# Gnn layer stack on one core: long scans and quarter table reads, and another order of TensorE's products in the edge stage

## The chip, the cores and the metric

The kernel runs on one core of one Trainium2 chip. The metric is the device time of one execution in microseconds, smaller being better, of which the median of several runs is given. All timed runs of a kernel compute the same outputs from the same inputs.

## What is computed

Inputs are 6250 nodes with 64 features (`x`), 200,000 edges (`src`, `dst`, sorted by `dst`) and three arrays of 64 features per edge. Four graph layers follow each other, each added to its input and layer-normalized:

```python
# layer 0: attention over the edges that end in one node
src_h = h[src]
se = concatenate([src_h, eh]); msg = leaky_relu(se @ W_msg); k = se @ W_k
q = concatenate([qrh, qeh]) @ W_q / 8
att = sum(q * k)
e = exp(att - segment_max(att, dst)[dst])
agg = segment_sum(e[:, None] * msg, dst) / segment_sum(e, dst)
hn = leaky_relu(agg @ W_out) + h          # then a norm; h itself where a node has no edge
# layer 1: three normalized hops, layer 2: one, layer 3: mean over sources and targets
x = segment_sum(deg_inv[row] * x[col], row)   # and the like
```

`dst` is 6250 times the square of a uniform number, so low nodes have many edges and high ones few. Layers 1 to 3 only need, for each pair of nodes, how many edges join them. The kernel counts that once as a 6272 x 6272 matrix of small integers and then runs the hops as dense products.

## The kernel before, in words

**Edge stage** (242 to 3044 us of the span). The edges lie as 125 rows of 1600 columns; a group is 8 columns (1000 edges), so there are 200 groups (`GROUPS`), in rings of four buffers. For each group:

- SP loads the edge features `kf` (two halves of the columns, in the lower and the upper 64 partitions) and `qf` (128 partitions) and stores the messages of an earlier group.
- POOL copies the group's source numbers to `gidx` (L445) and issues eight indirect DMAs (L447), each of which gathers 125 rows of the table of node projections. It can run up to three groups ahead of VectorE (the wait in front of L445).
- TensorE (`edge_group` under the tensor block) makes, for each of the 8 columns, a key product (L1247: 64 partitions of `kf` with `w_edge`, 128 values out, key and message together) and a query product (L1248: 128 partitions of `qf` with `wq`, 64 values out). They alternate key, query, key, query. The first four columns (half 0) are in the lower 64 partitions of `kf` and in PSUM banks 4 and 5, the last four (half 1) in the upper 64 and in banks 6 and 7. An f32 product is two weight loads and two matmuls in the trace. After each half `edge_mm` is raised, and one `meet` runs: eight f16 products (L1267) of one-hot matrices that VectorE made, which count edges between windows of nodes.
- VectorE (`edge_group` and `mark` under the vector block) waits for `edge_mm` and for the gather, adds, multiplies and reduces (L665 to L673), and makes two one-hot pairs for the group's meets (L681), which have to wait until earlier meets are over.

Each `meet` adds its product into one of 4 PSUM banks (0 to 3) at a place that was computed from the data; TensorE's sequencer reads eight places and two waiting counts for it from tables in SBUF (L1257, L1260, register loads). ScalarE empties these banks (`catch`): one bank holds a pair of windows, 784 pairs in 49 blocks of 16. For each pair it waits until TensorE is past it (a count from the table `done_need`), copies the bank out (L1032), does a part of the work of the block before (`after`: L1067, L1079, seven transposing DMAs L1053) and clears the bank (L1037), upon which TensorE may use it again (`free`). The 16 waiting counts of a block are read into registers at its start (L1024).

**Between the stages** VectorE runs four scans over the 1600 columns for the maximum of each segment (L718 to L728), and ScalarE takes the exponential (L1106).

**Running sums** (3078 to 3645 us). The messages (65 values an edge: 64 and a 1) are read back from DRAM in 20 blocks of 80 columns (`RUN`, `RUNS`), in a ring of four buffers `seg`. POOL multiplies a block by the exponentials (L482, 5200 values a partition). VectorE then runs 65 scans of 80 columns (L750), one for each of the 65 values, each of which begins with the last sum of the block before; `keep_on` is 0 where a new node begins. ScalarE's queue stores the block (L1114), but a block only when the next one has been scanned. When all are stored, POOL fetches the sum at each node's last edge with 49 indirect DMAs (L487).

The order on each engine is written out by hand; semaphores alone tie the engines. From 3710 us on the norms, the product with `W_out` and the hops follow, which the change does not touch.

## Time and profile before

Three runs took 4714.69, 4738.73 and 4740.76 us, the median being 4738.73 us. The profiled execution took 4705.1 us, with a span of 4703.3 us.

| engine | busy us | share of the span |
|---|---|---|
| TensorE matmul (PE) | 3603.6 | 77% |
| TensorE weight load (PEld) | 2895.5 | 62% |
| VectorE (DVE) | 2259.2 | 48% |
| ScalarE (ACT) | 1448.6 | 31% |
| GpSimd (POOL) | 2580.2 | 55% |

The engines' shares are means over stages of different kinds: TensorE is busy in the edge stage and in the hops and has almost nothing to do in between, VectorE is busy throughout the running sums. An operation's line number is that of the listing above. PEld and PE overlap, and matmul ends are modelled, so TensorE's pace is read from the distance between starts. Instructions of a sequencer (register loads, waits) are not counted as busy; what an engine loses by them stands as idle time ended by "issue". TensorE's granted clock is at 0.50 (1.2 GHz of 2.4) in the whole edge stage and in the running sums.

### The profile page before, as it was taken

What the parts mean: (1) busy time and instruction counts of PE and PEld (TensorE: products, weight loads), DVE (VectorE), ACT (ScalarE), POOL (GpSimd) and SP (SyncE); (2) the same over time, 40 slices, a digit from 0 to 9 for tenths busy, and PEclk for the clock granted to TensorE, in tenths of its full rate; (3) what the DMA queues carried; (4) which work ended last, traced back from release to release, by engine and by line L of the source; (5) the groups of instructions that cost most, each with busy time, mean ns of one, the idle gap of its engine ahead of it and who ended that gap; (6) DMA issues with size and microseconds to landing.
All of it is one profiled execution on the core that took longest, in us unless ns stands there. A gap on an engine that the chain in (4) does not pass through costs nothing. (4 is left out here: it accounts for less than half of the span.)

```text
span 4703.3 us, 76533 instructions
## 1 busy us (share of the span) xinstructions
PE 3603.6 (77%) x24515; PEld 2895.5 (62%) x24516; DVE 2259.2 (48%) x4413; ACT 1448.6 (31%) x2398; POOL 2580.2 (55%) x2001
## 2 busy tenths in 40 slices
PE   2199999999999999999988888800001348999998
PEld 2167777777767677666666666500001248999998
DVE  7344444444444444444444444579998161133213
ACT  0000234444445555656565656600000000000000
POOL 4788888888887777777777667445342400000000
PEclk9755555555555555555555555555555569999999
DMA  5144777889999899999998999757665137888885
GB/s 120 45 113 118 144 179 179 190 188 192 201 205 198 217 206 209 216 203 216 206 213 195 205 202 213 174 145 212 195 191 169 55 106 253 291 294 291 294 283 186
DMA packets 966893, 906.72 MB, mean 193 GB/s; under 512 B 754019, under 2 KB 841091, under 8 KB 961679
## 3 DMA queue, kind: packets, MB, share of 16 engines
q1 hardware_dynamic: 151339, 504.40, 36.1%
q10 hardware_dynamic: 681500, 288.90, 29.3%
q0 software_dynamic: 133904, 111.19, 11.3%
q8 instruction: 123, 2.02, 0.2%
q14 instruction: 27, 0.22, 0.0%
HBM read 556.83 MB, written 266.98 MB: 175 GB/s over the span
## 5 line engine op out<-in xcount | busy, mean ns | idle before, releaser
L447 POOL DMA_INDIRECT rows_mem<-node_projections,gidx x1600 | 2082.1, 1301 | 477.7 <-issue 460.8
L1247 PE MATMUL ps<-w_edge,feats 64*125 64x128 f32 x3200 | 1258.4, 495 | 60.0 <-DVE rows_mem L668 57.9
L1248 PE MATMUL ps<-wq,feats 128*125 128x64 f32 x3200 | 1088.4, 442 | 0.0
L1248 PEld LDWEIGHTS ps<-wq,feats 128*125 128x125 f32 x3200 | 788.4, 308 | 362.1 <-issue 362.1
L1247 PEld LDWEIGHTS ps<-w_edge,feats 64*125 64x125 f32 x3200 | 784.6, 304 | 323.8 <-issue 167.7
L665 DVE TENSOR_TENSOR rows_mem<-ps,rows_mem 125x256 f32<-125x256 f32 x400 | 169.7, 424 | 1484.4 <-PE ps L1248 1086.0
L1032 ACT ACTIVATE count_mem<-ps,sixteen 128x392 f16<-128x392 f32 x784 | 452.6, 577 | 1267.6 <-PE ps L1267 919.1
L1267 PE MATMUL ps<-count_mem 128*128 128x196 f16 x3136 | 600.3, 367 | 146.4 <-ACT ps L1037 131.8
L1267 PEld LDWEIGHTS ps<-count_mem 128*128 128x128 f16 x3136 | 468.9, 154 | 208.1 <-issue 170.3
L750 DVE TENSOR_TENSOR_SCAN seg<-keep_on,seg 125x80 f32<-125x80 f32 x1300 | 499.1, 462 | 34.9 <-POOL seg L482 31.5
L1328 PE MATMUL ps<-mem_a,ring 128*128 128x128 f16 (+1 forms) x7203 | 411.1, 220 | 67.0 <-DVE mem_a L871 67.0
L1328 PEld LDWEIGHTS ps<-mem_a,ring 128*128 128x128 fp8e4 x7203 | 410.7, 98 | 67.1 <-issue 67.1
L1037 ACT ACTIVATE ps<-ps 128x392 f32<-128x392 f32 x784 | 380.0, 485 | 160.7 <-issue 104.1
L1286 PE MATMUL ps<-ident,seg 125*65 125x125 f32 x1 | 0.5, 473 | 557.7 <-DVEq L763 557.7
L1079 ACT ACTIVATE count_mem<-count_mem,sixteen 128x896 fp8e4<-128x896 f16 x343 | 354.5, 1035 | 118.8 <-issue 115.4
L681 DVE TENSOR_TENSOR count_mem<-turned_lists,key_no 128x1568 f16<-128x1568 f16 x392 | 378.9, 967 | 23.4 <-PE ps L1267 23.3
L482 POOL TENSOR_TENSOR seg<-seg,mem_a 125x5200 f32<-125x5200 f32 x20 | 231.3, 11569 | 270.2 <-DMA seg<-messages 270.1
L1067 ACT ACTIVATE count_mem<-count_mem,sixteen 128x896 fp8e4<-128x896 f16 x343 | 355.2, 1036 | 53.6 <-issue 52.5
L1286 PEld LDWEIGHTS ps<-ident,seg 125*65 125x65 f32 x1 | 0.2, 185 | 557.8 <-DVEq L763 557.8
L896 DVE SCALAR_TENSOR_TENSOR node_mem<-ps,node_mem 128x192 f32<-128x192 f32 (+2 forms) x70 | 29.9, 434 | 569.2 <-ACT node_mem L1138 569.2
L1328 PE MATMUL ps<-xs_next,ring 128*128 128x128 f16 x4802 | 274.4, 220 | 6.7 <-issue 6.7
L1328 PEld LDWEIGHTS ps<-xs_next,ring 128*128 128x128 fp8e4 x4802 | 273.9, 98 | 7.1 <-issue 7.1
(226 smaller groups left out, 2173.9 us busy)
## 6 DMA issues: line engine op xcount, KB each, us to landing
ring<-capped_counts SPq DMA_DIRECT2D x245, 784.0 KB, 4.6
feats<-in_edge_q SPq DMA_DIRECT2D x200, 500.0 KB, 6.4
counts_to_turn<-count_mem ACTq DMA_DIRECT2D x49, 1568.0 KB
feats<-in_edge_k SPq DMA_DIRECT2D x200, 250.0 KB, 4.3
messages<-msg_mem SPq DMA_DIRECT2D x200, 227.5 KB
seg<-messages SPq DMA_DIRECT2D x20, 2275.0 KB
running_sums<-seg ACTq DMA_DIRECT2D x20, 2275.0 KB
capped_counts_turned<-count_mem ACTq DMA_DIRECT2D x49, 784.0 KB
```

The lines of the kernel that those rows point to most:

```text
L447: gp.indirect_dma_start(gat[:, u, j, :], None, table, bass.IndirectOffsetOnAxis(ap=gidx[:, u, j:j + 1], axis=0), bounds_check=last_node, o ...
L482: gp.tensor_tensor(seg[:, u, :, :], seg[:, u, :, :], exp_w[:, bass.ds((RING * i + u) * RUN, RUN)].unsqueeze(2).to_broadcast([ROWS, RUN, MS ...
L681: ins = v.tensor_tensor(one_hot[:, s, :, :, :], values[:, bass.ds(o * OCT, OCT)].rearrange("p (q k) -> p q k", k=2).unsqueeze(2).to_broadc ...
L750: ins = v.tensor_tensor_scan(seg[:, u, :, c], keep_on[:, bass.ds(g * RUN, RUN)], seg[:, u, :, c], 0.0 if first else seg[:, (u - 1) % RING, ...
L1032: sc.activation(caught[:, s, :, nodes], held.rearrange("p (n h) -> p h n", h=BLOCKS), ACT.Copy if raw else ACT.Relu, **({} if raw else dic ...
L1037: sc.activation(held, held, ACT.Copy, scale=0.0).then_inc(to.free, 1)
L1067: ins = sc.activation(capped_t[:, cols], caught[:, cols], ACT.Relu, bias=sixteen[:, 0:1], scale=-1.0, saturate=False)
L1079: ins = sc.activation(capped_c[:, cols], turned[:, cols], ACT.Relu, bias=sixteen[:, 0:1], scale=-1.0, saturate=False)
L1247: pe.matmul(o[:, 0:2 * DIM], kf[h * DIM:(h + 1) * DIM, u, c * ROWS:(c + 1) * ROWS], w_edge[h * DIM:(h + 1) * DIM, :], start=True, stop=True)
L1248: m = pe.matmul(o[:, 2 * DIM:3 * DIM], qf[:, u, t * ROWS:(t + 1) * ROWS], wq[:, :], start=True, stop=True)
L1267: pe.matmul(windows[:, bass.ds(places[q], KEYS)], in_lane[:, s, q // 2, :, q % 2], in_key[:, s, q // 2, :, q % 2], start=False, stop=False ...
L1328: m = pe.matmul(tile_of(stage, s, width), slot[:, j, s * LANES:(s + 1) * LANES], xs[k % 2][:, b0 + j, 0:width], start=(lot == 0 and j == 0 ...
```

## The change

`RUN` becomes 40, so there are 40 blocks of 40 columns. VectorE itself multiplies a block by the exponentials and writes it with the columns innermost (`by_col`, two buffers), adds the last sums of the block before to the first column where the node goes on (`keep_first`), and runs one scan over all 65 x 40 = 2600 values; its factors `keep_cols`, with 0 at the first column of each of the 65 values, are written by ScalarE (`spread_keep`), which also copies the sums back to the old order in `seg` (`sums_by_row`) and stores each block as soon as it is scanned. POOL's multiplication goes. ScalarE reads `done_need` four counts at a time, in front of pairs 0, 4, 8 and 12 of a block. In the edge stage TensorE makes the four query products of half 0, then the eight key products, alternating between lower and upper 64 partitions, then the four query products of half 1; `edge_mm` is raised after the keys and after the last queries; both meets come at the group's end. The rest of the diff declares semaphores and replaces `keep_on[:, 0:1]` by `keep_first[:, 0:1]` where the rows are joined.

```diff
@@ -33,7 +33,7 @@
 RING = 4
 SUB = 40
 SUBS = COLS // SUB
-RUN = 80
+RUN = 40
 RUNS = COLS // RUN
 WIN = 4
 KEYS = WIN * BLOCKS
@@ -188,6 +188,9 @@
         sb = allocator(ph)
         seg = sb("seg", [ROWS, RING, RUN, MSGW], F32)
         keep_on = sb("keep_on", [ROWS, COLS], F32)
+        by_col = sb("by_col", [ROWS, 2, MSGW, RUN], F32)
+        keep_cols = sb("keep_cols", [ROWS, 2, MSGW, RUN], F32)
+        keep_first = sb("keep_first", [ROWS, RUNS], F32)
         row_keep = sb("row_keep", [ROWS, 1], F32)
         row_diag = sb("row_diag", [ROWS, ROWS], F32)
         tail_t = sb("tail_t", [MSGW, 2, ROWS], F32)
...
@@ -475,14 +478,9 @@
             for u in range(RING):
                 gp.wait_ge(msg_out[u], BOTH * ITERS)
             gp.iota(node_of[:, :], [[1, PADDED]], base=0, channel_multiplier=0, allow_small_or_imprecise_dtypes=True).then_inc(node_listed, 1)
-            gp.wait_ge(exp_done, 2)
-            with gp.Fori(0, RUNS // RING) as i:
-                for u in range(RING):
-                    gp.wait_ge(seg_in[u], BOTH * (i + 1))
-                    gp.tensor_tensor(seg[:, u, :, :], seg[:, u, :, :],
-                                     exp_w[:, bass.ds((RING * i + u) * RUN, RUN)].unsqueeze(2).to_broadcast([ROWS, RUN, MSGW]), ALU.mult).then_inc(weighed, 1)
             for u in range(RING):
                 gp.wait_ge(seg_out[u], BOTH * (RUNS // RING))
+            gp.wait_ge(line_pe, 5)
             for b in range(BLOCKS):
                 gp.indirect_dma_start(agg[:, b, :], None, sums, bass.IndirectOffsetOnAxis(ap=last_i[:, b:b + 1], axis=0),
                                       bounds_check=last_edge, oob_is_err=False).then_inc(ends_in, 16)
@@ -741,18 +739,33 @@
             v.wait_ge(node_listed, 1)
             step(v.tensor_scalar(node_of[:, :], node_of[:, :], row_first[:, 0:1], None, ALU.is_equal))
 
-            def run_sums(i, u, first=False):
+            run_firsts = keep_on[:, :].rearrange("p (g t) -> p g t", t=RUN)[:, :, 0]
+            step(v.tensor_copy(keep_first[:, :], run_firsts))
+            settled()
+            step(v.memset(run_firsts, 0.0))
+            settled()
+            v.nop().then_inc(keep_ready, 1)
+
+            def run_sums(i, u, first=False, second=False):
                 g = RING * i + u
+                w = u % 2
+                v.wait_ge(seg_in[u], BOTH * (i + 1))
+                if not (first or second):
+                    v.wait_ge(by_row, g - 1)
+                v.tensor_tensor(by_col[:, w, :, :], seg[:, u, :, :].rearrange("p t c -> p c t"),
+                                exp_w[:, bass.ds(g * RUN, RUN)].unsqueeze(1).to_broadcast([ROWS, MSGW, RUN]), ALU.mult).then_inc(weighed, 1)
                 v.wait_ge(weighed, g + 1)
                 if not first:
                     v.wait_ge(scanned, g)
-                for c in range(MSGW):
-                    ins = v.tensor_tensor_scan(seg[:, u, :, c], keep_on[:, bass.ds(g * RUN, RUN)], seg[:, u, :, c],
-                                               0.0 if first else seg[:, (u - 1) % RING, RUN - 1, c:c + 1], ALU.mult, ALU.add)
-                ins.then_inc(scanned, 1)
+                    v.scalar_tensor_tensor(by_col[:, w, :, 0], by_col[:, 1 - w, :, RUN - 1], keep_first[:, bass.ds(g, 1)],
+                                           by_col[:, w, :, 0], ALU.mult, ALU.add).then_inc(carried, 1)
+                    v.wait_ge(carried, g)
+                v.wait_ge(keep_spread, g + 1)
+                column = by_col[:, w, :, :].rearrange("p c t -> p (c t)")
+                v.tensor_tensor_scan(column, keep_cols[:, w, :, :].rearrange("p c t -> p (c t)"), column, 0.0, ALU.mult, ALU.add).then_inc(scanned, 1)
 
             for u in range(RING):
-                run_sums(0, u, first=(u == 0))
+                run_sums(0, u, first=(u == 0), second=(u == 1))
             with v.Fori(1, RUNS // RING) as i:
                 for u in range(RING):
                     run_sums(i, u)
...
@@ -1021,14 +1034,15 @@
 
                 caught, turned, _, _, capped_t, capped_c = views
                 before = caught[:, 1 - s, :, :].rearrange("p h c -> p (h c)")
-                _, needs = nc.values_load_multi_w_load_instructions(
-                    bass.at_runtime_partition(done_need[0:1, :], b // (LANES // BLOCK_PAIRS))[:, bass.ds((b % (LANES // BLOCK_PAIRS)) * BLOCK_PAIRS, BLOCK_PAIRS)],
-                    engines=[mybir.EngineType.Activation], min_val=CREDIT + 1, max_val=OCTS * OCT + CREDIT)
                 for j in range(BLOCK_PAIRS):
+                    if j % BANKS == 0:
+                        _, needs = nc.values_load_multi_w_load_instructions(
+                            bass.at_runtime_partition(done_need[0:1, :], b // (LANES // BLOCK_PAIRS))[:, bass.ds((b % (LANES // BLOCK_PAIRS)) * BLOCK_PAIRS + j, BANKS)],
+                            engines=[mybir.EngineType.Activation], min_val=CREDIT + 1, max_val=OCTS * OCT + CREDIT)
                     bank = j % BANKS
                     held = ps[:, bank, 0:PAIR]
                     nodes = slice(j * 2 * WIN, (j + 1) * 2 * WIN)
-                    sc.wait_ge(to.met, needs[j])
+                    sc.wait_ge(to.met, needs[j % BANKS])
                     sc.activation(caught[:, s, :, nodes], held.rearrange("p (n h) -> p h n", h=BLOCKS), ACT.Copy if raw else ACT.Relu,
                                   **({} if raw else dict(bias=sixteen[:, 0:1], scale=-1.0))).then_inc(to.caught, 1)
                     if not first:
@@ -1106,13 +1120,31 @@
             sc.activation(exp_w, seg_f, ACT.Exp).then_inc(exp_done, 2)
 
 
-            with sc.Fori(0, RUNS // RING) as i:
+            def spread_keep(g, w):
+                sc.activation(keep_cols[:, w, :, :], keep_on[:, bass.ds(g * RUN, RUN)].unsqueeze(1).to_broadcast([ROWS, MSGW, RUN]), ACT.Copy).then_inc(keep_spread, 1)
+
+            def sums_by_row(g, u):
+                sc.activation(seg[:, u, :, :], by_col[:, u % 2, :, :].rearrange("p c t -> p t c"), ACT.Copy).then_inc(by_row, 1)
+                sc.wait_ge(by_row, g + 1)
+                for rows in ROW_PARTS:
+                    sc.dma_start(sum_rows[rows, bass.ds(g * RUN, RUN), :].rearrange("p t c -> p (t c)"),
+                                 seg[rows, u, :, :].rearrange("p t c -> p (t c)")).then_inc(seg_out[u], 16)
+
+            sc.wait_ge(keep_ready, 1)
+            spread_keep(0, 0)
+            spread_keep(1, 1)
+            with sc.Fori(0, RUNS // RING - 1) as i:
                 for u in range(RING):
                     g = RING * i + u
-                    sc.wait_ge(scanned, g + 2)
-                    for rows in ROW_PARTS:
-                        sc.dma_start(sum_rows[rows, bass.ds(g * RUN, RUN), :].rearrange("p t c -> p (t c)"),
-                                     seg[rows, u, :, :].rearrange("p t c -> p (t c)")).then_inc(seg_out[u], 16)
+                    sc.wait_ge(scanned, g + 1)
+                    spread_keep(g + 2, u % 2)
+                    sums_by_row(g, u)
+            for u in range(RING):
+                g = RUNS - RING + u
+                sc.wait_ge(scanned, g + 1)
+                if g + 2 < RUNS:
+                    spread_keep(g + 2, u % 2)
+                sums_by_row(g, u)
 
 
             def product_copies(k, part):
@@ -1238,16 +1270,28 @@
                 g = RING * i + u
                 pe.wait_ge(kf_in[u], 16 * (i + 1))
                 pe.wait_ge(qf_in[u], 16 * (i + 1))
-                for h in range(2):
-                    if not (first and u == 0):
-                        pe.wait_ge(edge_v_done, g * 2 + h - 1)
+                def out_of(h, c):
+                    t = h * (TILES // 2) + c
+                    return ps[0:ROWS, 4 + t // 2, (t % 2) * 3 * DIM:(t % 2 + 1) * 3 * DIM]
+
+                def queries(h):
                     for c in range(TILES // 2):
                         t = h * (TILES // 2) + c
-                        o = ps[0:ROWS, 4 + t // 2, (t % 2) * 3 * DIM:(t % 2 + 1) * 3 * DIM]
-                        pe.matmul(o[:, 0:2 * DIM], kf[h * DIM:(h + 1) * DIM, u, c * ROWS:(c + 1) * ROWS], w_edge[h * DIM:(h + 1) * DIM, :], start=True, stop=True)
-                        m = pe.matmul(o[:, 2 * DIM:3 * DIM], qf[:, u, t * ROWS:(t + 1) * ROWS], wq[:, :], start=True, stop=True)
-                    m.then_inc(edge_mm, 1)
-                    if not first:
+                        m = pe.matmul(out_of(h, c)[:, 2 * DIM:3 * DIM], qf[:, u, t * ROWS:(t + 1) * ROWS], wq[:, :], start=True, stop=True)
+                    return m
+
+                if not (first and u == 0):
+                    pe.wait_ge(edge_v_done, g * 2 - 1)
+                queries(0)
+                if not (first and u == 0):
+                    pe.wait_ge(edge_v_done, g * 2)
+                for c in range(TILES // 2):
+                    for h in range(2):
+                        m = pe.matmul(out_of(h, c)[:, 0:2 * DIM], kf[h * DIM:(h + 1) * DIM, u, c * ROWS:(c + 1) * ROWS], w_edge[h * DIM:(h + 1) * DIM, :], start=True, stop=True)
+                m.then_inc(edge_mm, 1)
+                queries(1).then_inc(edge_mm, 1)
+                if not first:
+                    for h in range(2):
                         meet((i - 1) * (2 * RING) + 2 * u + h, h, count, first_views)
 
             def meet(o, s, to, views):
...
-            pe.transpose(ps[0:MSGW, 0, 0:ROWS], seg[:, RING - 1, RUN - 1, :], ident[0:ROWS, 0:ROWS])
+            pe.transpose(ps[0:MSGW, 0, 0:ROWS], by_col[:, (RUNS - 1) % 2, :, RUN - 1], ident[0:ROWS, 0:ROWS])
```

## Rows read from the trace of the kernel before

**Rows 1.** Windows by stage: stretch, length, busy us per engine (instructions), clock, DMA share, GB/s.

```profile
242.00:1044.00 802.00, 787.07 (x2831) 587.11 (x2831) 380.94 (x710) 227.02 (x367) 660.83 (x545) 0.50 0.68 160
1044.00:2017.00 973.00, 932.39 (x3361) 689.42 (x3360) 456.01 (x840) 529.99 (x861) 767.25 (x641) 0.50 0.94 204
2017.00:3044.00 1027.00, 920.09 (x3312) 678.19 (x3311) 451.02 (x830) 619.47 (x1011) 713.49 (x602) 0.50 0.93 204
...
3078.00:3645.00 567.00, 21.09 (x97) 20.51 (x97) 510.02 (x1309) 0.37 (x1) 237.50 (x21) 0.50 0.65 184
```

**Rows 2.** Groups by line, 242 to 1044 us: form, count, busy us, mean ns, idle before.

```profile
L447 POOL DMA_INDIRECT rows_mem<-node_projections,gidx x485 | 645.0, 1330 | 140.8 <-issue 129.7 <-POOL gidx L445 11.1
...
L673 DVE TENSOR_REDUCE mem_c<-rows_mem 125x512 f32 (+1 forms) x61 | 41.5, 680 | 0.0
```

**Rows 3.** The same from 1044 to 2017 us.

```profile
L673 DVE TENSOR_REDUCE mem_c<-rows_mem 125x512 f32 x70 | 47.6, 680 | 0.0
```

**Rows 4.** The same from 2017 to 3044 us.

```profile
L447 POOL DMA_INDIRECT rows_mem<-node_projections,gidx x536 | 682.2, 1273 | 163.6 <-issue 163.6
...
L1267 PE MATMUL ps<-count_mem 128*128 128x196 f16 x1104 | 213.2, 367 | 105.9 <-ACT ps L1037 100.5 <-issue 5.5
L1032 ACT ACTIVATE count_mem<-ps,sixteen 128x392 f16<-128x392 f32 x352 | 202.7, 576 | 285.2 <-issue 160.3 <-PE ps L1267 124.9
...
L445 POOL COPY gidx<-src_mem 125x8 int32 (+1 forms) x66 | 31.5, 478 | 118.0 <-DVE rows_mem L668 117.7
```

**Rows 5.** Timeline of TensorE in one group: start us, busy us, what.

```profile
613.70 0.79 PE L1247 MATMUL ps<-w_edge,feats 64*125 64x128 f32 x2
614.42 0.68 PE L1248 MATMUL ps<-wq,feats 128*125 128x64 f32 x2
615.03 0.79 PE L1247 MATMUL ps<-w_edge,feats 64*125 64x128 f32 x2
...
618.87 1.51 PE L1267 MATMUL ps<-count_mem 128*128 128x196 f16 x8
```

**Rows 6.** Groups by line of the span: two streams of one kind of product.

```profile
L1216 PE MATMUL ps<-w_node,feats 64*128 64x128 f32 x98 | 21.3, 420 | 3.6 <-DVEq L568 3.6
L1292 PE MATMUL ps<-into,node_of 125*128 125x65 f32 x98 | 21.2, 418 | 0.5 <-DVEq L774 0.5
```

**Rows 7.** Register instructions of two lines, with count: ns min/median/max.

```profile
L1260 PEldq FUSED_REGOPS  x1176: 112/152/163, 280.1 to 3038.8; - x196
...
L1260 PEldq TENSOR_LOAD <-free_need x392: 529/548/4016, 280.3 to 3037.9; - x196
...
L1024 ACTq TENSOR_LOAD <-done_need x49: 1235/3733/4908, 167.7 to 3003.2; - x49
```

**Rows 8.** Timeline, the last two blocks of the running sums and their end.

```profile
3575.17 10.94 POOL L482 TENSOR_TENSOR seg<-seg,mem_a 125x5200 f32<-125x5200 f32 x1 [15.63 <-DMA seg<-messages]
...
3577.58 26.36 DVE L750 TENSOR_TENSOR_SCAN seg<-keep_on,seg 125x80 f32<-125x80 f32 x65 [0.21 <-DVE seg L750]
...
3604.15 18.02 DVE L750 TENSOR_TENSOR_SCAN seg<-keep_on,seg 125x80 f32<-125x80 f32 x65 [0.21 <-DVE seg L750]
...
3645.00 1.06 POOL L487 DMA_INDIRECT agg<-running_sums,last_i  x1 [58.89 <-DMA running_sums<-seg]
```

**Rows 9.** Timeline, from the edge stage's end to the first running sums.

```profile
3045.58 3.49 DVE L718 TENSOR_TENSOR_SCAN feats<-mem_c 125x1600 f32<-125x1600 f32 x1
...
3068.49 1.82 DVE L728 TENSOR_TENSOR feats<-mem_c,feats 125x1600 f32<-125x1600 f32 x1
...
3076.83 1.54 ACT L1106 ACTIVATE mem_a<-feats 125x1600 f32<-125x1600 f32 x1 [4.04 <-DMA capped_counts<-count_mem]
...
3084.69 3.49 DVE L742 TENSOR_SCALAR node_of<-node_of,row_first 125x6272 f32<-125x6272 f32 x1
```

**Rows 10.** Timeline of VectorE where it reads 49 sums, 65 values apart.

```profile
3714.01 0.20 DVE L827 TENSOR_SCALAR den<-agg 128x49 f32<-128x49 f32 x1
...
3714.75 0.21 DVE L831 TENSOR_TENSOR den<-den,has 128x49 f32<-128x49 f32 x1
```

6 lines of the change are left out of this document (3 added, 3 removed).

## Prediction

> **What bounds the kernel now.** I read the windows by stage first. The edge stage (three windows, 242 to 3044 us) and the running sums (3078 to 3645 us) are three quarters of the span, and only they change [rows 1]. Then I read the groups by line and the waits inside the edge stage, because a stage with TensorE 90 to 98% busy need not be bound by TensorE.
>
> There is one reduction L673 a group. The first window starts and ends on one and holds 61, thus 60 periods in 802 us, 13.4 us a group. The second adds 70 in 973 us, 13.9 us. The remaining 69 of the 200 take 1027 us, 14.9 us [rows 1 to 3]. The work of edges is the same in each group, so the growth needs a cause.
>
> Early, POOL never waits for anybody: its gathers have 645.0 us of work and 140.8 us of its own issue gaps and nothing else worth naming [rows 2]. With 485 / 8 = 60.6 groups that is 13.0 us a group, and 0.3 with the copies of indices. TensorE needs nearly the same: a key product starts, the query product 0.72 us later, the next key product 0.61 us after that, so a column takes 1.33 us; four take 5.3 us, a meet with its gaps 1.3 us, a group 2 x 6.6 = 13.2 us [rows 5]. The two engines are tied.
>
> Late, POOL could do a group in (682.2 + 163.6 + 31.5) / 67 = 13.1 us, but waits 117.7 us for VectorE, which waits for TensorE, which waits 105.9 us for a cleared bank from ScalarE [rows 4]. ScalarE itself has idle time ended by "issue" of 160.3 us in front of L1032, mostly one stretch of about 8 us a block. That is the table read: one register load of 16 counts takes 3.7 us in the middle, and the 16 counts are then checked one by one [rows 4, 7]. With four banks TensorE can't bridge 8 us, and at 13.2 us of a group's 13.3 it can't catch up either. Each stall is thus added to the time.
>
> In the running sums VectorE is the bound: 65 scans take 18.0 us when POOL rests and 26.4 us when POOL multiplies beside them; VectorE stands for the difference, 8.3 us a block, in which POOL's operation holds what both need [rows 8].
>
> **The running sums after the change.** The old stage goes from 3078.4 us (end of L1106) to the first gather of last sums at 3645.0 [rows 8, 9], 566.6 us.
>
> VectorE, a block of 2600 values: the multiplication by proportion to L728 (1600 values, 1.82 us) 2.96 us; the scan to L718 (3.49 us) 5.67 us; the carry of 65 values 0.2 us, as L827 for 49; four handovers of 0.04 us, the step between L827's end and the next start [rows 9, 10]. That is 9.0 us. POOL's multiplication, and with it the 8.3 us, is gone.
>
> DMA: share 0.65 of 567 us are 369 us of all queues for 20 old blocks, 18.4 us each, so 9.2 us for a new one, since the bytes are the same [rows 1].
>
> ScalarE: two copies of 2600 values at 2.5 us (L1106: 1.54 us for 1600) and two issues, about 6 us [rows 9]. It lies beside VectorE's 9 and costs nothing as long as it stays below that; a block's sums are copied out 5 us after its scan, before VectorE wants the buffer for the block after next.
>
> VectorE and DMA are both at their limit and a ring of four stands between them, so I take 9.4 us, a little above the larger. Bounds: 9.0 from below (VectorE alone), and from above 11.4 if load and store queue behind each other. The first multiplication starts when L742 is over, at 3088.2, plus 1 us for the new small steps. 3089 + 40 x 9.4 = 3465. The tail (copy out, one store of half the old size) I take as 9 us, against 23 now (3622.2 to 3645.0), as stores no longer lag by a block [rows 8]. The gathers begin at 3474: **171 us less** (bounds 190 and 90).
>
> The multiplication reads `seg` with a step of 65 values and ScalarE reads `by_col` with a step of 40. No row has 2600 such reads, but L827 reads 49 values 65 apart in 0.20 us and L831 49 adjacent ones in 0.21 us [rows 10]: no price for the step. The Trainium skill ("SBUF — State Buffer", in the section on door 1, the DMA port swizzle) says that each access to a new 16-byte line pays a penalty, so f32 values more than 4 apart should be slow; by this rule the stage would save much less. The row speaks against it.
>
> **The edge stage after the change.** TensorE: a stream of one kind runs at 21.3 us / 98 = 0.217 us a pass, 0.43 us a product, for 64 partitions with 128 values as well as for 125 with 65 [rows 6]. Alternating kinds costs 0.72 and 0.61 [rows 5]; the rest is the array running empty at each change between 64 and 128 partitions. The new group has two such changes in place of some sixteen. Queries 8 x 0.43 = 3.4 us, keys 8 x 0.43 = 3.4 us, two changes at (1.33 - 0.86) / 2 = 0.24 to 0.35 us, two meets 2.7 us: 10.2 us in place of 13.2. If keys in different halves ran side by side, they would take 1.7 to 3.4 us; if each still paid its change, 5.8 us and the group 12.5. All three are below POOL's 13.1 to 13.4, so it doesn't matter which.
>
> Thus **POOL becomes the bound** of the whole stage, and that is late next. Its gathers and copies stay as they are: 13.1 us late, 13.3 early. DMA is at 0.93 to 0.94 already from 1044 us on [rows 1], which makes landings later but is covered by the ring of four.
>
> ScalarE, late: 352 catches are 22 blocks in 1027 us, 46.7 us each, of which 124.9 / 22 = 5.7 us wait for TensorE; so it can do a block in 41.0 us, and with 69 / 22 = 3.14 groups a block that is 13.1 us a group [rows 4]. It is nearly tied too. The quarter reads don't shorten its work. At their shortest TensorE's load of two counts takes 0.53 us and ScalarE's of 16 takes 1.24 [rows 7], so a load has a fixed price, and there are now four. Between 4 x 0.55 and 4 x 3.7 us I take one at 3.7 (behind the block's own store) and three of 0.6 to 2, together 7 to 8 us in place of 3.7; about 1 us of each hides behind activations that are already queued. The sum stays about even, but the longest stall falls from 8 to about 4 us, and TensorE, with 3 us to spare in a group, makes up for it.
>
> So: 60 periods at 13.3 (3 us less), 70 at 13.35 (39 less), 69 at 13.6 (88 less), the last with some of ScalarE's stalls left: **130 us less**. Bounds: none of the late gain (42 less), and every period at POOL's shortest, 8 gathers at about 1.57 us plus 0.4, 12.95 us (225 less).
>
> What lies between the stages and behind 3645 us stays.
>
> **Sum.** 4705.1 - 130 - 171 = 4404 us against the profiled execution. That one is 33.6 us below the median of the runs shown, 4738.73; against the median it is **4438 us**.
>
> **The rivals.**
> - ScalarE is the bound late: quarter reads at 3.7 us each and about 1.1 us of checks give 4 x 4.8 = 19 us of sequencer a block in place of about 8. Some 4 hide, the block is at 41 - 8 + 19 - 4 = 48 us, 15.3 us a group, no less than now. For it: the middle of 3.7 in rows 7. Against it: only the first stands behind the big store. Late gain gone: 42 + 171, **4526 us**.
> - Steps of 65 and 40 values cost double: 2.96 us more a block on VectorE, 12 us x 40 = 480 in place of 376; 130 + 67, **4542 us**. Against it rows 10.
> - The order of products doesn't do what it says, as alternating halves pays at each key. TensorE at 12.5 us is still below POOL; the time is the forecast's within 20 us, so this one shares its range.
> - POOL is quicker without the waits, and the sums run at 9.0: 225 + 187, **4327 us**. For it: late gathers of 1273 ns against early 1330 [rows 2, 4]; against it: early, where POOL is the bound, it is the slow value that holds.
> - Slower: TensorE's sequencer. The two meets now stand together, and the second one's register loads can start only when the first one's products are issued. Before, each had four columns (5.3 us) to hide behind. A meet has two loads and some twenty register instructions; at 0.55 and about 0.12 us (a fused one has 0.15 [rows 7]) that is 3.5 us. A group is then 2 us of first queries, which the keys' wait puts in front, plus 2 x 3.5 = 9 us, and hidden. If the loads take 2.1 us each, as the maximum of 4.0 allows, it is 2 + 2 x 6.6 = 15.2 us, and 199 x 15.2 = 3025 in place of 2802: 223 more, 171 less, **4791 us**. It decides from 14.9 us a group on, for loads of 2 us in the mean; half of them lie below 0.55.
>
> **Chances.** Forecast (with the third rival) 0.62, ScalarE 0.14, steps 0.06, quicker POOL 0.12, sequencer 0.05, the rest 0.01. Two runs of this kernel can lie 26 us apart, so about 1% (47 us) is what a measurement can tell from no change. Only the sequencer's case is slower; it and a part of the unknown rest leave 0.05 for slower, 0.03 for within 1% and 0.92 for faster. The range 4350 to 4560 takes in the forecast's bounds, ScalarE and the steps, and leaves out the sequencer and the better part of the quicker POOL.
>
> **What would show it.** Right: POOL's copies L445 hardly wait in any third of the stage; periods near 13.4 in all three; key and query products 0.43 us apart inside their runs; idle time in front of L1032 in pieces of 2 to 4 us; one scan of 5.6 us and one multiplication of 2.9 us a block, blocks 9 to 10 us apart, DMA share near 1 there. Wrong: late periods of 14.5 or more (who ends TensorE's idle time tells whether ScalarE or the register loads), a multiplication of 5 us or more, or ScalarE's copies above 4 us.

## The result, and the profile after

The changed kernel takes **4568.02 us** (median of 4 runs, 4557.56 to 4574.05) against 4739.74 for the kernel before beside it: a ratio of 0.9637, 95% interval 0.9585 to 0.9689. It is faster, as forecast, but gains 172 us where 301 were forecast (4438), and ends 8 us outside the range. The profiled execution took 4564.12 us, 141 less than the profiled one of before.

A line number is that of the kernel which the view is of. The windows by stage (stretch, length, busy us of PE, PEld, DVE, ACT, POOL, clock, DMA share, GB/s); the first three answer to rows 1 with 60, 70 and 69 periods again:

```profile
242.00:1037.00 795.00, 504.24 (x2819) 429.48 (x2818) 377.11 (x709) 226.82 (x366) 654.30 (x543) 0.50 0.71 161
1037.00:1988.00 951.00, 600.05 (x3360) 507.18 (x3360) 455.85 (x841) 528.25 (x855) 775.82 (x641) 0.50 0.98 208
1988.00:3006.00 1018.00, 596.93 (x3312) 492.21 (x3312) 459.97 (x829) 618.28 (x1007) 743.88 (x604) 0.50 0.97 206
3047.00:3503.00 456.00, 9.76 (x43) 9.18 (x44) 438.30 (x130) 301.80 (x81) 6.21 (x1) 0.50 0.75 228
```

TensorE's busy time fell by more than a third, yet the edge stage took 2764 us in place of 2802. The DMA share rose from 0.94 and 0.93 to 0.98 and 0.97. The running sums (end of the exp to the first gather of last sums) fell from 566.6 to 455.9 us, 111 where 171 were forecast; VectorE is busy 438 of their 456 us.

The groups by line in the running sums (form, count, busy us, mean ns, idle before) name the reason:

```profile
L1127 ACT ACTIVATE seg<-by_col 125x2600 f32<-125x2600 f32 x39 | 204.7, 5248 | 3.3 <-DVE by_col L765 3.3
L1124 ACT ACTIVATE keep_cols<-keep_on 125x2600 f32 x36 | 85.4, 2371 | 122.3 <-DVE by_col L765 122.3
...
L765 DVE TENSOR_TENSOR_SCAN by_col<-keep_cols,by_col 125x2600 f32<-125x2600 f32 x40 | 223.0, 5574 | 1.4
L755 DVE TENSOR_TENSOR by_col<-seg,mem_a 125x2600 f32<-125x2600 f32 x40 | 194.0, 4849 | 0.2 <-DVE keep_on L745 0.2
L760 DVE SCALAR_TENSOR_TENSOR by_col<-by_col,keep_first 125x65 f32<-125x65 f32 x39 | 13.5, 346 | 5.0
```

The scan has its forecast price, 5.57 us (5.67). The multiplication takes 4.85 us where 2.96 were forecast, the carry 0.35 for 0.2. A block is thus 10.85 us of VectorE, handovers included. ScalarE's copy that walks in steps takes 5.25 us, its copy that reads in order 2.37.

TensorE's timeline in one group (start us, busy us):

```profile
600.75 1.25 PE L1280 MATMUL ps<-wq,feats 128*125 128x64 f32 x5
601.94 2.07 PE L1290 MATMUL ps<-w_edge,feats 64*125 64x128 f32 x16
603.94 1.94 PE L1280 MATMUL ps<-wq,feats 128*125 128x64 f32 x8
607.98 1.49 PE L1311 MATMUL ps<-count_mem 128*128 128x196 f16 x8 [2.10 <-issue]
614.59 1.49 PE L1311 MATMUL ps<-count_mem 128*128 128x196 f16 x8 [5.12 <-issue]
```

Eight keys take 2.0 us from start to next start, 0.25 each, where a product of 64 partitions needs 0.43 in a stream of its own kind [rows 6]: the keys of the two halves do run side by side. Four queries take 1.94. The edge products of a group are 1.94 + 2.07 + 1.94 = 5.95 us in place of 8 x 1.33 = 10.6 [rows 5], even less than forecast. The two meets wait for "issue", the register loads; between them 5.1 us are free. The order does for TensorE what it says; what became of that time is the question.

The late groups by line, from 1988 to 3006 us, answering to rows 4:

```profile
L450 POOL DMA_INDIRECT rows_mem<-node_projections,gidx x538 | 718.1, 1335 | 160.5 <-issue 158.8 <-POOL gidx L448 1.1 <-DVE rows_mem L666 0.6
...
L1311 PE MATMUL ps<-count_mem 128*128 128x196 f16 x1104 | 217.9, 363 | 417.6 <-ACT ps L1051 249.7 <-issue 136.6 <-DVE count_mem L679 30.9
...
L679 DVE TENSOR_TENSOR count_mem<-turned_lists,key_no 128x1568 f16<-128x1568 f16 x138 | 134.3, 973 | 362.4 <-PE ps L1311 362.3
...
L448 POOL COPY gidx<-src_mem 125x8 int32 x63 | 25.3, 402 | 74.1 <-DVE rows_mem L666 73.7
```

VectorE's marks in the kernel before, from 2017 to 3044 us:

```profile
L681 DVE TENSOR_TENSOR count_mem<-turned_lists,key_no 128x1568 f16<-128x1568 f16 x138 | 133.4, 967 | 20.9 <-PE ps L1267 20.8
```

TensorE waits 250 us for cleared banks (before 100), VectorE waits 362 us ahead of its marks, the one-hot matrices, for TensorE's meets (before 21), and POOL still waits 77 us for VectorE, 74 of them in the line above (before 118). POOL's mean gather went from 1273 ns [rows 4] to 1335.

ScalarE's idle time a block, read record by record from 2100 to 2950 us, before and after: table reads 6.7 and 3.6 us, waiting for TensorE 4.3 and 1.4, issuing transfers 3.0 and 3.6, "own transfers" 2.1 and 7.6. The last counts two things: waits for its own transfers to land (0.2 and 3.3), and what the issue of a transposed load lasts beyond 1.5 us (1.9 and 4.3; the median issue lasts 1.2, the longest 7.75). A block took 46.7 us in both. From the issue of a block's store to the wait at pair 4 being over it is 15 us in both kernels; before, the long table read lay over part of that.

### The profile page after: what moved, and what is told of

It reads as the page before. It is cut to its first block, busy times and chain, and to the rows that moved or that the text cites. A ratio compares the mean times of both kernels' runs of the same rounds, so it can differ in the third digit from the quotient of the medians.

```text
span 4562.0 us, 76135 instructions
## 1 busy us (share of the span) xinstructions
PE 2659.8 (58%) x24515; PEld 2366.0 (52%) x24516; DVE 2192.8 (48%) x3234; ACT 1753.8 (38%) x2478; POOL 2381.3 (52%) x1981
## 4 chain that ended last, share of the span: by engine, by line
POOL 27%; PE 23%; issue 15%; DMA 12%; DVE 9%; ACT 8%; ACTq 6%; POOLq 0%; SPq 0%; DVEq 0%
POOL rows_mem L450 22%; PE ps L1372 15%; DMA counts_to_turn<-count_mem 8%; ACTq L1067 4%; DVE by_col L755 3%; DMA count_mem<-counts_to_turn 3%; PE ps L1385 3%; DVE by_col L765 2%; POOL msg_mem L460 2%; ACT count_mem L1046 2%; PE ps L1280 2%; ACT ps L1051 2%; ACTq L1039 1%; ACT count_mem L1093 1%; ACT seg L1127 1%
## 5 line engine op out<-in xcount | busy, mean ns | idle before, releaser
L450 POOL DMA_INDIRECT rows_mem<-node_projections,gidx x1600 | 2130.6, 1332 | 469.5 <-issue 444.3
L1311 PEld LDWEIGHTS ps<-count_mem 128*128 128x128 f16 x3136 | 399.4, 129 | 1021.8 <-issue 980.4
L1280 PE MATMUL ps<-wq,feats 128*125 128x64 f32 x3200 | 766.4, 420 | 260.5 <-DVE rows_mem L666 254.6
L1280 PEld LDWEIGHTS ps<-wq,feats 128*125 128x125 f32 x3200 | 704.0, 327 | 348.5 <-DVE rows_mem L666 214.2
L1290 PE MATMUL ps<-w_edge,feats 64*125 64x128 f32 x3200 | 414.6, 435 | 0.0
L1290 PEld LDWEIGHTS ps<-w_edge,feats 64*125 64x125 f32 x3200 | 355.3, 323 | 23.2
L485 POOL DMA_INDIRECT agg<-running_sums,last_i x49 | 49.0, 1000 | 464.3 <-DMA running_sums<-seg 449.7
L1170 ACT ACTIVATE node_mem<-ps 128x192 f32<-128x192 f32 (+2 forms) x70 | 24.6, 395 | 649.0 <-PE ps L1372 589.7
L679 DVE TENSOR_TENSOR count_mem<-turned_lists,lane_col 128x1024 f16<-128x1024 f16 x392 | 268.0, 684 | 0.0
```

What stands on the lines that cost most here:

```text
L450: gp.indirect_dma_start(gat[:, u, j, :], None, table, bass.IndirectOffsetOnAxis(ap=gidx[:, u, j:j + 1], axis=0), bounds_check=last_node, o ...
L679: ins = v.tensor_tensor(one_hot[:, s, :, :, :], values[:, bass.ds(o * OCT, OCT)].rearrange("p (q k) -> p q k", k=2).unsqueeze(2).to_broadc ...
L1280: m = pe.matmul(out_of(h, c)[:, 2 * DIM:3 * DIM], qf[:, u, t * ROWS:(t + 1) * ROWS], wq[:, :], start=True, stop=True)
L1290: m = pe.matmul(out_of(h, c)[:, 0:2 * DIM], kf[h * DIM:(h + 1) * DIM, u, c * ROWS:(c + 1) * ROWS], w_edge[h * DIM:(h + 1) * DIM, :], start ...
L1311: pe.matmul(windows[:, bass.ds(places[q], KEYS)], in_lane[:, s, q // 2, :, q % 2], in_key[:, s, q // 2, :, q % 2], start=False, stop=False ...
```

## The experiments

All timed kernels. Each ratio is to runs of the kernel before beside it on the same chip (4720.78 to 4739.74 us). The periods are those of the profiled execution, counted as in the prediction; the last column is the time from the start of the exp, which itself lasts 1.5 us, to the first gather of last sums:

```
kernel                       us       ratio [95%]              early  middle late   sums
before                       4739.74  1                        13.36  13.90  14.88  568
the change                   4568.02  0.9637 [0.9585, 0.9689]  13.25  13.58  14.75  457.5
quarter reads alone          4650.44  0.9840 [0.9817, 0.9863]  13.44  13.87  14.26  568
order alone                  4739.19  1.0047 [1.0015, 1.0079]  13.26  14.03  15.20  569
scans alone                  4622.69  0.9778 [0.9749, 0.9806]  13.37  14.16  15.25  457.5
change, meets spread         4538.73  0.9601 [0.9569, 0.9633]  13.29  13.69  14.42  457.6
change, old order            4556.28  0.9640 [0.9603, 0.9677]  13.44  13.87  14.25  457.5
change, early quarters       4538.26  0.9608 [0.9563, 0.9654]  13.19  13.70  14.33  457.5
change, lean loads           4459.09  0.9434 [0.9397, 0.9471]  13.23  13.32  13.46  457.5
change, strided write        4559.09  0.9635 [0.9595, 0.9676]  13.27  13.60  14.70  471.2
change, nothing turned       4494.40  0.9521 [0.9491, 0.9551]  13.30  13.51  14.51  404.9
meets spread + early q.      4509.07  0.9540 [0.9505, 0.9575]  13.29  13.66  14.19  457.5
same, turned from pair 5     4545.69  0.9630 [0.9589, 0.9672]  13.34  13.48  14.65  457.5
```

Kernels that don't differ from the change in the edge stage show late periods of 14.75, 14.70, 14.51 and 14.47 (the last is the one with extra products), and those with the old edge stage 14.88 and 15.25: 0.3 to 0.4 us of a late period is what one profile can differ from another by chance. In the profiled executions of quarter reads alone, scans alone and strided write the granted clock of TensorE stands at 1.00 (2.4 GHz) in the edge stage, in all others at 0.50 (1.2 GHz). A key product took 495 ns in the mean with quarter reads alone and with scans alone as in the kernel before, and no time or period here goes with the clock, so the table can be read across.

**Each part alone.** The first puts only the quarter reads (`if j % BANKS == 0:` load 4 counts) into the kernel before, the second only TensorE's new order, the third only the long scans with ScalarE's copies.

> The kernel before with the quarter table reads alone. Theory A (late in the edge stage ScalarE waits for the landing of its own store of a block, some 15 us after its issue, and the 8 us table read only lay over that wait): the read goes from 6.5 to about 4 us a block and the wait for the landing takes its place, late groups stay at 14.8 us, total within 15 us of before. Theory B (the read was the cost, and the two meets at the end of a group gave the gain back): here the meets are still apart, so late groups fall to 14.0 us and the total by 50 to 80 us.

> The kernel before with the new order of products and meets alone, table read whole. Theory A: TensorE has 3 us to spare and catches up after each 8 us read, ScalarE no longer waits for it, so 25 to 45 us less than before. Theory B (both meets together find too few cleared banks, and a whole 8 us read makes that worse): late groups at 15 us or more, total the same as before or up to 40 us more.

> The kernel before with the long scans alone. From the profile of the changed kernel: blocks of 10.85 us, the stretch from the exponential to the first gather of last sums 456 us in place of 567, so 111 us less (4629 us), and the edge stage untouched. If the parts depend on each other, it is off this by more than 15 us.

Quarter reads alone gain 70 us, as theory B said (late period 14.26), but what theory A spoke of is there too: ScalarE's wait for its store at pair 4 goes from 0.2 to 2.2 us a block, its own transfers from 2.1 to 3.7. Scans alone gain 98, 13 less than expected. The order alone loses 18 (its interval lies just above 1), with late periods of 15.20: theory B. 70 + 98 = 168 is already nearly the gain of the whole change, 172. The order is worth nothing by itself, although it is the part that frees over 4 us of TensorE a group.

**The old order with the other two parts.** It leaves out only the hunk of TensorE.

> The kernel before with quarter table reads and long scans, in its old order of TensorE. Theory A (the new order of queries and keys gives the kernel nothing, and the three parts do not act on each other): the gain is that of the two parts measured alone, 70 and 98 us (4650.44 and 4622.69 against 4720.78), so about 168 to 180 us and a ratio of 0.962 to 0.965, with ends of the late groups near 14.3 us as with quarter reads alone. Theory B (the new order works only together with the other parts, since TensorE's shorter group is of use once ScalarE no longer stands in the table read): clearly slower than the whole change, a ratio of 0.970 or more, with early and middle periods back at 13.4 and 13.9 us and none of the late gain.

0.9640 against 0.9637: the same, theory A. The order gives 0.2 and 0.3 us of an early and a middle period and takes 0.5 of a late one (14.25 and 14.26 in the two kernels with quarter reads in the old order, 14.47 to 14.75 in the four in the new one). The late groups of the old order:

```profile
L450 POOL DMA_INDIRECT rows_mem<-node_projections,gidx x556 | 705.9, 1270 | 169.7 <-issue 169.7
...
L1299 PE MATMUL ps<-count_mem 128*128 128x196 f16 x1146 | 220.3, 366 | 60.0 <-ACT ps L1051 38.7 <-issue 20.8
...
L679 DVE TENSOR_TENSOR count_mem<-turned_lists,key_no 128x1568 f16<-128x1568 f16 x142 | 137.1, 966 | 0.0
...
L448 POOL COPY gidx<-src_mem 125x8 int32 (+1 forms) x68 | 32.5, 478 | 78.5 <-DVE rows_mem L666 78.2
```

In the old order VectorE never waits ahead of a mark, and a gather takes 1270 ns. POOL waits for VectorE about as long as in the changed kernel (78.5 for 77 us). What differs for POOL is its own work: 65 ns x 8 gathers = 0.5 us a group, the size of 14.75 - 14.25. The changed kernel's timeline shows where it comes from:

```profile
2527.47 1.26 POOL L450 DMA_INDIRECT rows_mem<-node_projections,gidx  x1 [0.30 <-issue]
2528.08 0.97 DVE L679 TENSOR_TENSOR count_mem<-turned_lists,key_no 128x1568 f16<-128x1568 f16 x1 [3.02 <-PE ps L1311]
2528.97 0.68 DVE L679 TENSOR_TENSOR count_mem<-turned_lists,lane_col 128x1024 f16<-128x1024 f16 x1
2529.03 1.76 POOL L450 DMA_INDIRECT rows_mem<-node_projections,gidx  x1 [0.30 <-issue]
2531.09 1.26 POOL L450 DMA_INDIRECT rows_mem<-node_projections,gidx  x1 [0.30 <-issue]
```

The gather that starts within a running mark takes 1.76 us, the others 1.26. Being beside a mark is not enough: the gather of 2527.47 us has one begin in its middle and takes 1.26. Over all late gathers of the changed kernel, one that starts while a mark still has over 0.2 us to go lasts 1.63 us in the mean (some 90 of 536), longer the more is left (1.3 us where the first mark of a pair began 0.8 us before it, 2.0 where it began 0.1 before), and one within whose first 0.9 us a mark begins lasts 1.27 (72). In the old order 199 gathers overlap a mark (228 in the new), but nearly all first marks of a pair begin 0.05 to 0.17 us behind a gather's start, where they cost nothing, and at most 2 gathers met the dear case. In the new order the marks, held back by TensorE's meets, begin anywhere in a gather. That the late loss of the order is this and no more isn't shown: no run changes it alone, and late periods don't follow the gathers (scans alone has gathers of 1269 ns and 15.25 us; the kernel with both edits below 1319 and 14.19). The order does a second thing late: the issues of the transposed loads last 3.4 to 6.0 us a block beyond 1.5 each in all kernels with it but the lean one, against 1.8 to 2.0 in three of the four in the old order (3.7 in scans alone). ScalarE's own transfers are 6.5 us with the order alone, 3.7 with the quarter reads alone and 7.6 with all.

**Where the meets stand.** The change puts both meets at the end of a group; this one puts the first back ahead of `queries(1)`:

```
     m.then_inc(edge_mm, 1)
+    meet(... + 2 * u, 0, ...)
     queries(1).then_inc(edge_mm, 1)
-    for h in range(2):
-        meet(... + 2 * u + h, h, ...)
+    meet(... + 2 * u + 1, 1, ...)
```

> The changed kernel with the first meet moved in front of the second four queries, the second meet behind them; the number of changes between 64 and 128 partitions stays. Theory A: ScalarE and its DMAs set the late pace, so within 15 us of the changed kernel (4568 us). Theory B: the eight products of the first meet get their banks 2 to 3 us earlier, so VectorE's marks wait less (362 us late now) and late groups fall by 0.5 to 1 us, 40 to 80 us less.

VectorE's wait ahead of the marks falls from 362 to 91 us, as it should, the late period by 0.33 (not more than profiles differ by chance) and the ratio by 0.0036, inside both intervals: between the two theories. TensorE still waits 258 us for cleared banks (250), so the meets' place isn't the cause of that wait. By itself the run proves little.

**Where the quarters are read.** `if j < 4:` reads quarter `j`, so that all four are ahead of the wait for the store at pair 4.

> The changed kernel with its four quarter reads at pairs 0, 1, 2 and 3 of a block in place of pairs 0, 4, 8 and 12. Theory A (in the kernel before, the long table read lay over the landing of the block's store, and cutting it up laid some 5 us of that landing bare: 7.51 us a block of waiting for own transfers against 1.77): all four reads are again ahead of the wait at pair 4, ScalarE's wait for its own transfers falls by 1 to 4 us a block, the late period goes from 14.75 to about 14.0 to 14.5 us, total 15 to 50 us less than the changed kernel, a ratio near 0.955 to 0.960. Theory B (transfers are the bound of these groups, busy 0.97 of the time, and ScalarE's waits only show it): late period within 0.2 us of 14.75, ratio 0.960 to 0.967.

0.9608; ScalarE's own transfers are 5.9 us a block in place of 7.6, its wait at pair 4 is 1.8 in place of 3.0. The direction is theory A's, the size again no more than chance allows.

**Both, and the turn at pair 5.**

> The changed kernel with both edits that gained alone: the first meet ahead of the second four queries (0.9601) and the four quarter reads at pairs 0 to 3 (0.9608). Theory A (the two waits are different ones and the transfers still have room for both): late period 14.0 to 14.2 us, about 25 to 45 us under the changed kernel, ratio 0.955 to 0.959. Theory B (both only give the same DMA engines, busy all the time from here on, fewer gaps, so the second finds nothing): late period 14.3 to 14.4, ratio 0.959 to 0.962.

> As the kernel with both edits, and ScalarE waits for its store and begins the transposed loads at pair 5 of a block in place of pair 4, so that the store has a fifth pair to land behind. Theory A (the landing is still waited for): ScalarE's wait for own transfers falls further, late period another 0.1 to 0.3 us, total 7 to 25 us less than without it. Theory B (transfers bound the late groups, and the time moves to another wait): within 5 us of it; or slower by up to 20 us, since each transposed piece then has four pairs in place of five until it is needed.

With both edits the time is **4509.07 us, ratio 0.9540 [0.9505, 0.9575]**, all of it better than both kernels: the intervals of it and of the change no longer meet. Late period 14.19. Theory B doesn't hold: alone the edits gave 0.0036 and 0.0029, together 0.0097. Beginning the transposed loads one pair later then costs 37 us. The store's landing is covered (the wait for it falls to 0.3 us a block), but ScalarE's own transfers rise from 6.0 to 7.7 us a block: the long issues from 3.7 to 5.8, and the waits for the transposed pieces, each needed four pairs after its load in place of five, from about 0.7 to 1.7. Why the issues last longer is open. Both theories missed that size.

**Fewer bytes.** From the fifth group on `edge_q[..., 0:250]` is loaded in place of all 1,000 columns; the attention of these groups is computed from old columns, so the outputs are wrong, but each engine does the same work.

> The changed kernel, but from the fifth group on it loads only 250 of the 1,000 columns of the query features of a group (375 of 500 KB left out), so the attention values of those groups come from old columns. Instruction counts are the same. Theory A (the DMA engines, busy 0.98 and 0.97 of the middle and late stretch, are what bounds these groups): the SyncE queue takes 24.7% of the late stretch for 68.6 MB, so 24 MB less is about 8.8% of a period of 14.75, 1.3 us: late period 13.5, middle at GpSimd's 13.3, total about 100 us less than the changed kernel, ratio 0.940 to 0.946. Theory B (ScalarE and TensorE bound the late groups through each other, transfers have room): DMA share falls to 0.88 to 0.90 and the late period stays above 14.4, ratio above 0.958.

This is the run that decides. Late period 13.46 (13.5 expected), middle 13.32, and 86 us less than the strided-write kernel, timed beside it, less the 13.7 us by which its sums are longer (4559.09 - 13.7 = 4545.4): theory A. DMA queues of the changed kernel from 1988 to 3006 us and of this one from 1988 to 2890 (packets, MB, share of 16 engines), and two of its lines from 1970 to 2897 us:

```profile
q10 hardware_dynamic: 304480, 106.00, 55.5%
q1 hardware_dynamic: 29623, 68.62, 24.7%
q0 software_dynamic: 43092, 35.11, 16.8%
```

```profile
q10 hardware_dynamic: 293464, 102.05, 57.6%
q1 hardware_dynamic: 28864, 42.19, 17.3%
q0 software_dynamic: 43055, 35.08, 16.9%
```

```profile
L451 POOL DMA_INDIRECT rows_mem<-node_projections,gidx x548 | 736.0, 1343 | 159.2 <-issue 147.4 <-POOL gidx L449 11.6 <-DVE rows_mem L667 0.2
...
L449 POOL COPY gidx<-src_mem 125x8 int32 (+1 forms) x67 | 17.9, 266 | 0.7
```

POOL's copies wait 0.7 us in all: only in these late groups is POOL the bound, at (736.0 + 159.2 + 17.9) / 68.5 = 13.3 us. ScalarE's own transfers are 2.7 us a block for 7.6, its long issues 0.9 for 4.3. So the late groups of the changed kernel are bound by transfers. The way from there to POOL is a chain read from the waits, of which no link was tested by itself: busy DMA engines, late issues and landings at ScalarE, late cleared banks, late meets at TensorE, late marks at VectorE, late copies at POOL.

**The multiplication: the other side stepped.** It reads `seg` in order and writes `by_col` with a step of 40.

> The changed kernel with the multiplication of the segment stage walking its input in the order in which it lies and writing each column with a step of 40 values (160 bytes), where it read with a step of 65 values (260 bytes) and wrote without one. Same values, same count. Theory A (only the operand that is read with a wide step costs): the multiplication falls from 4.85 to 2.9 to 3.1 us, VectorE to about 9.0 us a block, and a block takes 9.0 to 9.6 us, bound by VectorE or by the DMA share of 0.75 times 10.85 = 8.1 us; exp to gather 456 to about 390, total about 65 us less, ratio 0.948 to 0.952. Theory B (a wide step costs on the written side too, as ScalarE's copy with a step of 160 bytes took 5.25 us where its copy without one took 2.37): multiplication 4.5 to 5.5 us, block 10.5 to 11.5, ratio 0.960 to 0.967.

```profile
L755 DVE TENSOR_TENSOR by_col<-seg,mem_a 125x2600 f32<-125x2600 f32 x40 | 207.7, 5193 | 0.2 <-DVE keep_on L745 0.2
```

5.19 us in place of 4.85, sums 13.7 us longer: the written side costs at least as much. Theory B.

**Nothing turned.** It reads and writes in the order in which the values lie, so the sums are those of wrongly ordered values.

> The changed kernel with the multiplication of the segment stage reading its 2,600 values in the order in which they lie and writing them in that order too, so that the sums are those of wrongly ordered values; counts and shapes are the same. Theory A (the walk by 65 values, whichever side has it, costs 1.9 us a block): multiplication 2.9 to 3.0 us, VectorE 8.9 us a block, a block 8.9 to 9.3 us, exp to the first gather from 457.5 to 380 to 395 us, total about 65 to 75 us less than the changed kernel, ratio 0.946 to 0.951. Theory B (the time of the multiplication is of its broadcast operand or of two operands read beside a loading DMA, not of the walk): 4.5 to 4.9 us, nothing changes, ratio 0.962 to 0.966.

```profile
L755 DVE TENSOR_TENSOR by_col<-seg,mem_a 125x2600 f32<-125x2600 f32 x40 | 114.1, 2853 | 26.1 <-DMA seg<-messages 25.9 <-DVE keep_on L745 0.2
```

2.85 us, 2.0 less, and 52.6 us off the sums (457.5 to 404.9). It is not the 75 to 80 of 40 x 2.0, as VectorE now waits 26 us for loads, at a DMA share of 0.85. Theory A on the price, short on the stage: 404.9 us where it gave 380 to 395. Multiplications start 9.5 us apart in the mean, near the 9.4 of the forecast.

**The price of steps by itself.** After the running sums, with POOL and the loads still, three operations of each form.

> The changed kernel with 51 extra VectorE operations after the segment stage, three of a form, with GpSimd and the loads still: products of 2,600 float32 values read with a step of 1, 2, 4, 5, 8, 13 and 65 values, or written with a step of 1, 2, 4, 8, 40 and 65 values, and scans of 2,600 values read with a step of 1 and 4 and of 160 with 1 and 65. 
```profile
L825 DVE TENSOR_TENSOR_SCAN keep_cols<-keep_cols,seg 125x2600 f32<-125x2600 f32 x3 | 16.7, 5574 | 0.1
L828 DVE TENSOR_TENSOR_SCAN keep_cols<-keep_cols,seg 125x2600 f32<-125x2600 f32 x3 | 16.7, 5574 | 0.1
L819 DVE TENSOR_TENSOR keep_cols<-seg,keep_cols 125x2600 f32<-125x2600 f32 x3 | 15.6, 5213 | 0.1
...
L804 DVE TENSOR_TENSOR keep_cols<-seg,keep_cols 125x2600 f32<-125x2600 f32 x3 | 14.4, 4787 | 0.1
...
L813 DVE TENSOR_TENSOR keep_cols<-seg,keep_cols 125x2600 f32<-125x2600 f32 x3 | 14.3, 4764 | 0.1
L792 DVE TENSOR_TENSOR keep_cols<-seg,keep_cols 125x2600 f32<-125x2600 f32 x3 | 14.3, 4763 | 0.1
L801 DVE TENSOR_TENSOR keep_cols<-seg,keep_cols 125x2600 f32<-125x2600 f32 x3 | 13.9, 4642 | 0.1
L810 DVE TENSOR_TENSOR keep_cols<-seg,keep_cols 125x2600 f32<-125x2600 f32 x3 | 8.6, 2868 | 0.1
L789 DVE TENSOR_TENSOR keep_cols<-seg,keep_cols 125x2600 f32<-125x2600 f32 x3 | 8.6, 2867 | 0.1
L807 DVE TENSOR_TENSOR keep_cols<-seg,keep_cols 125x2600 f32<-125x2600 f32 x3 | 8.6, 2866 | 0.1
```

Products: 2.87 us with no step (L807) and with a step of 2 values read (L789) or written (L810); 4.76 with a step of 4 read (L792) or written (L813); 4.64 with 13 read (L801) and 4.79 with 65 (L804); 5.21 with 40 written (L819). Scans: 5.57 us with a step of 1 (L825) and 4 (L828), and 0.49 us for 160 values with a step of 1 and of 65 alike. Theory A, on both sides, but for the step of 2, where it expected a price in between: it is a cliff between 2 and 4 values, not a slope. The Trainium skill ("Advanced Engine Details and Errata", section Memory Cachelines) has a limit that fits: at least two accesses must hit a 16-byte line. Here two values of 4 bytes a line cost nothing and one a line costs 0.73 ns a value, (4.76 - 2.87) / 2600. The step of 3 wasn't run.

## Why the prediction was right and wrong

- **Direction, and the stages that pay: right.** The gain is of the edge stage and the sums, and the rest stands: 37.7 + 110.7 - 7 us against the profiled 141. Forecast: 130 + 171. The forecast took its sum off a median that lay 34 us above the profiled execution, so the medians differ by 30 us less than the missing 160.
- **Missed: the multiplication at 2.96 us.** It took 4.85, and with the carry the block 10.85 in place of 9.4. That is 60 us less gain. The step that failed is the reading of rows 10, "no price for the step". Operations of 49 values last 0.2 us, mostly a fixed part (49 values at 2.87 / 2600 us are 0.05); 49 values at 0.73 ns are 0.036 us, which the two rows, 0.20 and 0.21 us, can't exclude. With nothing turned the multiplication took 2.85. The rule that I set aside, of the Trainium skill ("SBUF — State Buffer"), that an access to a new 16-byte line pays a penalty, agrees with the runs; its limit of four float32 values does not, as a step of 4 costs in full. The rival on it, at 0.06, had the cause, and its chance was too low. Its price was too high: it gave the stage 67 us of gain with blocks of 12 us, and the stage gained 111. That its total, 4542, lies 26 us from the measured one is luck, since it held on to the 130 us of the edge stage, of which 38 came.
- **Missed: "POOL becomes the bound of the whole stage".** Early yes (13.25 against 13.3). In the middle 13.58 for 13.35, 16 us. Late 14.75 for 13.6, 79 us: the largest miss. The step that failed is "DMA is at 0.93 to 0.94 already, which makes landings later but is covered by the ring of four". The ring covers the loads of features; ScalarE's own store and transposed loads have no ring, and their queue takes 55.5% of the time of the 16 DMA engines. They cost ScalarE 7.6 us of idle time a block, 2.1 before. The lean loads gave late periods of 13.46, near the 13.6 that was forecast.
- **The quarter reads: mechanism right, size close, cover missed.** They are the part that gains late (14.88 to 14.26 alone). Their sum for a block, forecast 7 to 8 us of which 4 hidden, shows as 3.6 us of idle time. But the long read had covered the landing of the store: the wait at pair 4 is 0.2 us a block before, 2.2 with the quarter reads alone and 3.0 in the change. I costed the read and not what it hid. Most of the other growth of ScalarE's own transfers (from 2.1 to 7.6 us in all, 3.7 with the quarter reads alone) came with the new order.
- **TensorE's order: the mechanism right, and worth nothing.** The keys ran side by side (0.25 us), the group's edge products are shorter than forecast. But early POOL was the bound as much as TensorE, and late the transfers. The freed time shows late as waits for banks, 250 us in place of 39 in the old order. VectorE's marks moved to where they hold up POOL's gathers, which the prediction, leaving the gathers as they are, had not in its sum.
- **The rivals.** ScalarE as the late bound (4526) named the right stage and effect; the cause, 3.7 us for each read, was wrong: they took 0.5 us in the median. TensorE's sequencer was seen as "issue" before the meets (136.6 us late, 2.0 a group), but a group of 15.2 us did not come; no run takes it out. The quicker POOL didn't come: gathers got slower.
- **What lies between the stages** was forecast unchanged and grew by 7 us: with the new order the last reduction to the end of the exp is 37 to 41 us, with the old one 34. That it is the meets of the last groups, which now stand behind their products, is argued.

What stays open: whether the late loss of the new order is of the meets' place alone or also of the queries and keys, and why the transposed loads' issues last longer with it; the old order with bunched meets and the old order with lean loads were not run. Whether the best kernel would be as quick in the old order is open too.

## What to carry to other kernels

Before costing a faster engine, look at the DMA share of the stretch: here it was 0.93 before and 0.97 after, the transfers decided, and leaving out bytes was the one edit that told. Before shortening a stall, ask which landing it covers, and put the pieces where they cover it still. A price for a walk through memory must come from a row that is as long as the operation in question: a row of 49 values can't show it.

## What the runs showed that I had not expected

- Two-input float32 products on VectorE: 2.87 us for 2600 values at a step of 1 or 2 values, 4.64 to 5.21 at 4 and more, read or written; a scan of 2600 values has no such price at a step of 4. ScalarE's copy of 2600 values takes 2.37 us in order and 5.25 with a step of 40 values read.
- Key products with their data in different halves of the partitions overlapped almost wholly: eight in 2.0 us, against 0.43 each in a stream within one half and 1.33 apart with queries between.
- A gather of POOL that starts while one of VectorE's float16 marks runs ends later by nearly what is left of the mark (1.76 us in place of 1.26 in the timeline); a mark that begins behind the gather's start costs neither of them much (gathers 1.27 us late and 1.30 early, marks 0.97). The Trainium skill ("SBUF — State Buffer", section "SBUF: two separate sides") speaks of a port pair that such a VectorE operation with two inputs in SBUF and a GpSimd operation that reads SBUF lock against each other for the whole instruction. The first case agrees with it; the second doesn't, as the mark isn't held up.
- Freeing TensorE of a third of its busy time in the edge stage (2640 to 1701 us) changed the kernel's time by nothing measurable: 0.9637 with it, 0.9640 without (the two intervals leave room for about 0.6%).
